# Reordering all five instruction queues of a fused top-k attention and ternary feed-forward layer

## What was changed

The bodies of the work functions stay as they are, except for two waits. The lists of calls on all five queues are rewritten. Nothing is added to or taken from the computation, the buffers or the transfers. Of the long diff, the parts of most weight are below: GpSimd's queue (weight stages, normalization, down-weight loads, output), SyncE's loads, TensorE's opening and its passage from attention to the feed-forward, ScalarE's added wait, and VectorE's passage.

```diff
@@ GpSimd
             def x2_load(c):
                 if c >= 2:
                     e.wait_ge(d_y[c % 2], 16 * (c // 2))
                 else:
+                    e.wait_ge(a_ps, N_PASS)
                     for i in range(2):
                         e.wait_ge(d_x2s[i], 16 * 8)
...
-            clip(37)
-            dt_load(0)
-            ternary_store(36)
...
-            ternary_store(47)
-            for i in range(1, 4):
-                dt_load(i)
...
+            for i in range(45, 48):
+                clip(i)
+            for i in range(45, 48):
+                ternary_store(i)
+            for i in range(0, 4):
+                dt_load(i)
@@ SyncE
-            gu_load(0)
...
+            gu_load(0)
             xr_load(13)
...
+            k_trans(1, 0, 0)
+            k_trans(1, 0, 1)
+            k_trans(1, 1, 0)
+            k_trans(1, 1, 1)
             gu_load(16)
@@ TensorE, the opening
-            trans_xn(0)
-            trans_xn(1)
             col_biases()
-            for i in range(2, 6):
+            for i in range(0, 4):
                 trans_xn(i)
             row_biases(0)
+            qprime(0, 0)
+            trans_xn(4)
+            trans_xn(5)
+            qprime(0, 1)
             trans_xn(6)
             trans_xn(7)
-            qprime(0, 0)
-            row_biases(1)
+            qprime(0, 2)
             trans_xn(8)
             trans_xn(9)
-            qprime(0, 1)
+            row_biases(1)
             trans_xn(10)
             trans_xn(11)
-            qprime(0, 2)
+            qprime(0, 3)
@@ TensorE, from attention to the feed-forward
             trans_p(14)
+            gateup(0, 0, 0)
+            gateup(0, 0, 1)
             attnv(14)
-            for cc in range(3):
-                gateup(0, 0, cc)
             trans_p(15)
+            gateup(0, 0, 2)
+            attnv(15)
             gateup(0, 0, 3)
-            attnv(15)
@@ ScalarE
             def pt_out(t, half=None):
                 if t in PT_AFTER:
                     e.wait_ge(p_av, PT_AFTER[t] + 1)
+                elif t in (4, 5):
+                    e.wait_ge(p_pa, PSA["v", 15, 0] + 1)
@@ VectorE
+            x2_sum(11)
+            ln2_scale(6)
+            top8(14, 1)
+            ln2_out(6)
+            top8(14, 2)
             x2_sum(12)
-            top8(14, 1)
-            top8(14, 2)
             threshold(14)
             mask(14)
             fold(15)
             top8(15, 0)
+            top8(15, 1)
             x2_sum(13)
-            top8(15, 1)
             top8(15, 2)
             threshold(15)
             mask(15)
             x2_sum(14)
-            for cc in range(4):
-                gate_times_up(0, 0, cc)
-            gate_times_up(0, 1, 0)
+            for i in range(0, 3):
+                gate_times_up(0, 0, i)
             x2_sum(15)
```

More of the change, by code:

```diff
@@ L577, in x2_load, with y_store @@
                             ).then_inc(d_x2l[c % 2], 16)
-            x2_load(0)
-            x2_load(1)
-            for c in range(NT - 1):
+            def y_store(c):
                 e.wait_ge(v_y, c + 1)
@@ L584, in _ @@
                             ).then_inc(d_y[c % 2], 16)
-                if c + 2 < NT:
-                    x2_load(c + 2)
+            rstd1(1)
+            ln1_xn(1)
+            rstd1(3)
+            stage_load(0)
+            ln1_xn(3)
+            rstd1(5)
+            ln1_xn(5)
+            wvo_load(0)
+            stage_load(1)
+            rstd1(7)
+            ln1_xn(7)
+            rstd1(9)
+            ln1_xn(9)
+            rstd1(11)
+            wvo_load(1)
+            wvo_load(2)
@@ new lines, in _ @@
+            ln1_xn(11)
+            rstd1(13)
+            wvo_load(3)
+            wvo_load(4)
+            stage_load(2)
+            stage_load(3)
+            wvo_load(5)
+            ln1_xn(13)
+            rstd1(15)
+            wvo_load(6)
+            wvo_load(7)
+            ln1_xn(15)
+            for i in range(4, 34):
+                stage_load(i)
+            clip(0)
+            clip(1)
+            stage_load(34)
+            clip(2)
+            stage_load(35)
+            stage_load(36)
@@ new lines, in _ @@
+            clip(3)
+            ternary_store(0)
+            ternary_store(1)
+            stage_load(37)
+            stage_load(38)
+            clip(4)
+            clip(5)
+            ternary_store(2)
+            stage_load(39)
+            clip(6)
+            ternary_store(3)
+            stage_load(40)
+            rstd_2(0)
+            stage_load(41)
+            clip(7)
+            ternary_store(4)
+            stage_load(42)
+            clip(8)
+            ternary_store(5)
+            rstd_2(1)
@@ new lines, in _ @@
+            stage_load(43)
+            clip(9)
+            clip(10)
+            for i in range(6, 9):
+                ternary_store(i)
+            rstd_2(2)
+            stage_load(44)
+            stage_load(45)
+            clip(11)
+            stage_load(46)
+            rstd_2(3)
+            clip(12)
+            for i in range(9, 12):
+                ternary_store(i)
+            clip(13)
+            ternary_store(12)
+            clip(14)
+            stage_load(47)
+            stage_load(48)
@@ new lines, in _ @@
+            clip(15)
+            stage_load(49)
+            ternary_store(13)
+            rstd_2(4)
+            stage_load(50)
+            ternary_store(14)
+            ternary_store(15)
+            clip(16)
+            stage_load(51)
+            clip(17)
+            clip(18)
+            stage_load(52)
+            stage_load(53)
+            clip(19)
+            ternary_store(16)
+            ternary_store(17)
+            clip(20)
+            rstd_2(5)
+            stage_load(54)
@@ new lines, in _ @@
+            stage_load(55)
+            ternary_store(18)
+            clip(21)
+            clip(22)
+            ternary_store(19)
+            stage_load(56)
+            clip(23)
+            ternary_store(20)
+            stage_load(57)
+            clip(24)
+            rstd_2(6)
+            ternary_store(21)
+            stage_load(58)
+            ternary_store(22)
+            ternary_store(23)
+            stage_load(59)
+            clip(25)
+            stage_load(60)
+            clip(26)
@@ new lines, in _ @@
+            ternary_store(24)
+            ternary_store(25)
+            clip(27)
+            ternary_store(26)
+            stage_load(61)
+            stage_load(62)
+            clip(28)
+            stage_load(63)
+            clip(29)
+            stage_load(64)
+            clip(30)
+            clip(31)
+            ternary_store(27)
+            for i in range(65, 70):
+                stage_load(i)
+            rstd_2(7)
+            rstd_2(8)
+            stage_load(70)
+            stage_load(71)
@@ new lines, in _ @@
+            rstd_2(9)
+            stage_load(72)
+            rstd_2(10)
+            rstd_2(11)
+            stage_load(73)
+            stage_load(74)
+            rstd_2(12)
+            stage_load(75)
+            stage_load(76)
+            ternary_store(28)
+            ternary_store(29)
+            rstd_2(13)
+            ternary_store(30)
+            ternary_store(31)
+            rstd_2(14)
+            stage_load(77)
+            rstd_2(15)
+            for i in range(78, 82):
+                stage_load(i)
@@ new lines, in _ @@
+            clip(32)
+            clip(33)
+            stage_load(82)
+            stage_load(83)
+            clip(34)
+            clip(35)
+            ternary_store(32)
+            ternary_store(33)
+            stage_load(84)
+            stage_load(85)
+            ternary_store(34)
+            clip(36)
+            stage_load(86)
+            ternary_store(35)
+            clip(37)
+            stage_load(87)
+            stage_load(88)
+            ternary_store(36)
+            clip(38)
@@ new lines, in _ @@
+            stage_load(89)
+            clip(39)
+            clip(40)
+            ternary_store(37)
+            ternary_store(38)
+            stage_load(90)
+            stage_load(91)
+            clip(41)
+            clip(42)
+            ternary_store(39)
+            ternary_store(40)
+            stage_load(92)
+            stage_load(93)
+            ternary_store(41)
+            clip(43)
+            stage_load(94)
+            clip(44)
+            stage_load(95)
+            for i in range(42, 45):
+                ternary_store(i)
@@ L587, in _ @@
+            x2_load(7)
+            y_store(6)
+            x2_load(8)
+            y_store(7)
+            y_store(8)
+            x2_load(9)
+            x2_load(10)
+            y_store(9)
+            y_store(10)
+            x2_load(11)
+            x2_load(12)
+            y_store(11)
+            y_store(12)
+            x2_load(13)
+            x2_load(14)
+            y_store(13)
+            y_store(14)
+            x2_load(15)
             e.wait_ge(d_y[0], 16 * 8)
@@ L662, in gu_load @@
```

(334 more changed lines are left out.)

879 lines of the change are left out of this document (298 added, 581 removed).

## The computation

```python
def layer(x):                                   # x: 8 x 2048 x 1024, f32
    n = layernorm(x)
    q, k, v = (n @ W.T + b for W, b in ((Wq, bq), (Wk, bk), (Wv, bv)))
    s = q @ k.T / 32                            # 2048 x 2048 for each sequence
    p = softmax(keep only the 32 largest of each row of s)
    x = x + (p @ v) @ Wo.T + bo
    n = act_quant(layernorm(x))                 # each row rounded to 8 bits
    g, u = n @ ternary(Wg).T, n @ ternary(Wu).T # 1024 -> 4096
    return x + act_quant(silu(g) * u) @ ternary(Wd).T
```

## The kernel as it stood

| | before |
|---|---|
| device time, median of 3 | 1190.98 us |
| span of the profiled execution (slowest core) | 1187.8 us |
| spans of the 8 cores | 1183.5 to 1187.8 us |
| TensorE (PE) busy | 1130.8 us, 95% |
| VectorE (DVE) busy | 622.3 us, 52% |
| ScalarE (ACT) busy | 571.3 us, 48% |
| GpSimd (POOL) busy | 252.9 us, 21% |
| DMA | 227.63 MB, 192 GB/s mean |

### Its profile

How to read it: one execution, slowest core, us unless ns; L and a number is a source line. 1 busy time by engine, 2 the same in 40 slices (tenths; PEclk the granted TensorE clock), 3 DMA queues, 4 the chain that set the end, 5 groups by cost and what they waited for, 6 DMA issues and landing times.

```text
span 1187.8 us, 16799 instructions; the slowest of 8 cores (1183.5 to 1187.8 us)
## 1 busy us (share of the span) xinstructions
PE 1130.8 (95%) x5832; PEld 525.1 (44%) x5832; DVE 622.3 (52%) x906; ACT 571.3 (48%) x561; POOL 252.9 (21%) x326
## 2 busy tenths in 40 slices
PE   6799999999998996899999899999999999999998
PEld 2454444335443443444445344444444444444443
DVE  3818949821599998647884324323335223443211
ACT  1358888634676785747899443502124211215000
POOL 0441011220554565212231543000000000000000
PEclk9899999999998998899999989999999999999999
DMA  9999659533998998999854986575221672213641
GB/s 289 310 199 286 210 191 284 202 107 109 293 279 266 279 268 270 297 292 301 278 179 135 312 265 196 152 155 152 80 71 36 143 177 87 91 37 71 142 107 71
DMA packets 104195, 227.63 MB, mean 192 GB/s; under 512 B 55856, under 2 KB 55856, under 8 KB 91824
## 3 DMA queue, kind: packets, MB, share of 16 engines
q0 software_dynamic: 24976, 137.94, 38.3%
q1 hardware_dynamic: 70976, 72.89, 22.0%
q10 hardware_dynamic: 8160, 15.73, 4.2%
HBM read 188.83 MB, written 29.36 MB: 184 GB/s over the span
## 4 chain that ended last, share of the span: by engine, by line
PE 76%; DVE 8%; issue 7%; DMA 4%; ACT 2%; SPq 1%; POOL 1%; DVEq 0%; ACTq 0%; POOLq 0%
PE psA L944 16%; PE psA L956 16%; PE psA L985 9%; PE psC L985 9%; PE psA L849 5%; PE psC L922 5%; PE psA L886 5%; PE psA L822 4%; DMA xs<-x 3%; PE psA L860 2%; DMA ut<-scr_tu 2%; DVE fh L1781 1%; DVE t L1775 1%; PE psA L889 1%; DVE qinvx L1832 1%
## 5 line engine op out<-in xcount | busy, mean ns | idle before, releaser
L944 PE MATMUL psA<-gt,qx 128*128 128x512 fp8e4 x1024 | 243.6, 381 | 4.9 <-DMA ut<-scr_tu 4.9
L956 PE MATMUL psA<-ut,qx 128*128 128x512 fp8e4 x1024 | 242.5, 380 | 0.5 <-DVE h L1898 0.5
L1350 ACT ACTIVATE sg<-psA,sclg 128x512 f32<-128x512 f32 x128 | 87.5, 685 | 307.1 <-PE psA L944 305.6
L1898 DVE SCALAR_TENSOR_TENSOR h<-psA,sclu,sg 128x512 f32<-128x512 f32 x128 | 95.9, 750 | 227.8 <-PE psA L956 197.3
L944 PEld LDWEIGHTS psA<-gt,qx 128*128 128x128 bf16 x1024 | 99.9, 98 | 124.1 <-issue 7.0
L956 PEld LDWEIGHTS psA<-ut,qx 128*128 128x128 bf16 x1024 | 100.0, 98 | 121.0 <-issue 2.1
L849 PE MATMUL psA<-xn_fm,qx 128*128 128x512 bf16 x512 | 113.1, 379 | 3.0 <-ACT S_sb L1257 2.2
L351 POOL TENSOR_SCALAR stg<-stg,wm,wnm 128x2048 f32<-128x2048 f32 x48 | 104.7, 2181 | 43.6 <-DMA stg<-wd_r 17.2
L985 PE MATMUL psA<-dt,k_fm 128*128 128x512 fp8e4 x512 | 111.2, 379 | 0.0
L985 PE MATMUL psC<-dt,k_fm 128*128 128x512 fp8e4 x512 | 111.2, 379 | 0.0
L1264 ACT ACTIVATE stg<-stg 128x2048 f32<-128x2048 f32 x48 | 91.4, 1904 | 2.2 <-DMA stg<-wg_r 1.5
(11 more groups left out here) (153 smaller groups left out, 1247.1 us busy)
## 6 DMA issues: line engine op xcount, KB each, us to landing
stg<-wg_r POOLq DMA_DIRECT2D x32, 1024.0 KB, 8.1
stg<-wu_r POOLq DMA_DIRECT2D x32, 1024.0 KB, 7.0
stg<-wd_r POOLq DMA_DIRECT2D x32, 1024.0 KB, 9.1
gt<-scr_tg SPq DMA_DIRECT2D x17, 512.0 KB, 6.3
ut<-scr_tu SPq DMA_DIRECT2D x17, 512.0 KB, 8.5
xs<-x SPq DMA_DIRECT2D x16, 512.0 KB, 15.7
x2r<-x SPq DMA_DIRECT2D x16, 512.0 KB, 7.7
scr_x<-x2r SPq DMA_DIRECT2D x16, 512.0 KB, 5.9
```

What stands on the lines that cost most here:

```text
L944: mm = e.matmul(psA[cc % 2][:, 0:512], qx[:, c, ic, :], gt[i][:, ic * 512:(ic + 1) * 512], start=(ic == 0), stop=(ic == NE - 1))
L956: mm = e.matmul(psA[cc % 2][:, 512:1024], qx[:, c, ic, :], ut[i][:, ic * 512:(ic + 1) * 512], start=(ic == 0), stop=(ic == NE - 1))
L1350: e.activation(out=sg[cc % 2][:], in_=psA[cc % 2][:, 0:512], func=AF.Silu, bias=0.0, scale=sclg[:, c:c + 1]).then_inc(a_sg, 1)
L1898: e.scalar_tensor_tensor(out=h[cc][:, oc * 512:(oc + 1) * 512], in0=psA[cc % 2][:, 512:1024], scalar=sclu[:, c:c + 1], in1=sg[cc % 2][:], ...
```

## Measured

Change in run time: -1.3%.

The kernel after takes 1175.31 us (median of 4 runs, 1174.77 to 1177.93) against 1191.15 us before (also 4 runs): 15.8 us less, a ratio of 0.9873 with a 95% interval of 0.9859 to 0.9887. In the profiled executions the slowest core went from 1187.8 to 1174.1 us. The cores, which before ended within 4.3 us of each other, now end between 1162.4 and 1174.1 us. The intervals of the ratios are therefore wide, and where it matters I read stage lengths from the traces, as the median over the cores.

A forecast was written before the change was run, and what follows sets the result against it. TensorE was taken to bound the kernel, busy 95% of the span, with VectorE the limit late in attention. The terms -2 -5 -1 -2 +2 sum to -8 us, giving 1183 us in a range of 1174 to 1192.

The forecast's parts named there:

- Only reordered work around its gaps can move the end: Whole kernel: TensorE is busy 95% of the span and hardly waits after the middle, so only its gaps count.
- Two gate and up products ahead of attnv(14): Attention's end: these, and one more ahead of attnv(15), run while VectorE finishes the last masks; 5 of 19.0 us back.
- The mask chain ends perhaps 1 us sooner: Attention, VectorE: it waits 7.0 us for ScalarE's centred rows; putting those scalings later gains perhaps 1 us.
- The wait for the up weights: TensorE's 4.9 us wait follows a busy queue whose bytes don't change; counted as 0.
- Down-weight loads behind the last store, and column biases first: Down-weight loads queue behind the last ternary store; column biases precede two transposes that had filled a gap; 2 us lost.
- The opening: Kernel start: q' products go between transposes of the normalized input, where TensorE waits 5.0 us for GpSimd; 2 us back.
- 2 us from the clock: Between 400 and 500 us: fewer gaps keep TensorE's clock up; 2 us back of 6.3 us lost at 0.83.
- The risk, queues standing behind waits that came earlier in practice: VectorE's and ScalarE's queues stretch the mask chain, first down product waits for weights: 1200 us; slower given 0.13.

## Review

### Why the prediction was right in its direction and had the gain at half its size

The forecast was 1183 us, a gain of 8 us; the kernel gained 15.8 us and took 1175.31 us, at the low end of the stated range.

The main cause: TensorE's gaps in the attention stage and in group 1 of the feed-forward closed, because its order changed together with the orders of the queues that feed it, GpSimd's loads and clips among them. As medians over the cores, the time from the ninth to the 16th score tile fell from 131.3 to 126.1 us, from there to the gate products of pair 2 of group 0 from 92.2 to 87.1 us, and from group 1 to the first down product from 123.8 to 116.4 us. The last 442.2 us did not change at all. In the second stretch TensorE's new passage and the new orders around it were both needed, and in the third GpSimd's new list and those of TensorE, ScalarE and VectorE: runs with one of the two put back lost most of the gain. For the first stretch no run took the lists apart.

- **"Only reordered work around its gaps can move the end", and after the middle TensorE hardly waits.** The first holds: its busy time stayed at some 1130 us. The second doesn't: group 1 lies behind the middle, from 616 to 742 us, every core waited 2.6 to 4.9 us for up weights there, and it gave 7.4 us. Only from the first down product on do the two kernels run at the same length.
- **Two gate and up products ahead of attnv(14): 5 us.** Right in mechanism, and a little small: with this passage alone put back, the kernel after took 1182.34 us, 7.0 us more, and the stretch to pair 2 grew by 6.4 us. On the slowest core that is 4.9 us of waiting for the residual sum, and 1.7 us because attnv(14) then ran in part at the lower clock (8.57 us instead of 6.91). The 4.5 us for a softmax, which the sum took for the wait of the last transposes, stood ahead of the transposes of row tile 14, the last but one; it is gone too. But the step was argued as if it were TensorE's alone. Put into the kernel before by itself, the passage made it slower, 1197.30 us: the first gate and up weights then landed 11.21 us after their issue, with a 1 MB weight stage issued by GpSimd just before them, and TensorE waited 8.8 us for them. In the new lists that stage is not there and they land in 6.26 us.
- **The mask chain ends perhaps 1 us sooner.** Too small. The stretch from the ninth to the 16th score tile is 5.2 us shorter. VectorE's wait of 7.0 us for centred rows fell to 0.3 us, but it waits elsewhere instead (3.7 us for centred rows at an earlier step, where it was 1.6, and 5.6 us for loaded rows); all its waits between 300 and 435 us fell from 17.4 to 11.2 us on the slowest core, which is about what the stretch lost. With the new orders in the attention stage alone the stretch was as short (126.0 us) and the kernel took 1184.56 us. Which of the moved calls does it wasn't tried.
- **The wait for the up weights: 0, as the queue's bytes don't change.** This is the step that failed. The bytes are the same, their times are not, and how long a load takes goes by what it meets: before, a load of up weights in group 1 took up to 18.1 us, in the kernel after at most 14.8 us. Group 1 gave 7.4 us. Moving one 1 MB load of down weights behind the last store gave 2.6 us of that stretch; the rest needs both halves of the new lists. With only GpSimd's old list put back the stretch was 122.8 us; TensorE did not wait for weights but 5.7 us for ScalarE (1.6 in the kernel after), and ScalarE 22.3 us for clips instead of 8.7. With only the old lists of TensorE, ScalarE and VectorE it was 121.0 us, and the wait for the up weights returned with up to 5.3 us.
- **Down-weight loads behind the last store, and column biases first: 2 us lost.** Wrong for the loads: moving the first of them there cost 0.8 us at the down product and gave back 2.6 us before it, and with all the new lists the down products are not delayed at all. The column biases by themselves were not tried.
- **The opening: 2 us.** Wrong. TensorE's busy time between 30 and 60 us did rise, from 22.71 to 26.73 us, but the first q' products were only drawn forward: from 30 to 120 us it is busy 81.9 us before and 81.8 us after, and the ninth score tile starts at 302.7 us instead of 302.1. With the old opening put back the kernel took 1174.06 us.
- **2 us from the clock.** Too small: by the same arithmetic 450 to 500 us lost 6.3 us before and 41.70 x 0.07 = 2.9 us after, so 3.4 us came back in this stretch alone. In group 1, between 650 and 700 us, 45.08 us at 0.93 became 50.00 us at 1.00, some 3 us more.
- **The risk, queues standing behind waits that came earlier in practice.** It did not come to pass here, but it is real: a mixture of old and new lists in which one load of gate weights stood behind a load that waited for ScalarE waited 12.4 us there and took 1195.65 us.

Not settled: why the cores now differ by 11.7 us where they differed by 4.3. The spread is made in the attention stage: the ninth score tile starts between 300.1 and 305.4 us on the eight cores (before, 300.8 to 302.2), and pair 2 of group 0 between 511.7 and 521.8 us (before, 524.0 to 527.4); behind that it hardly grows. No run isolated what makes it.

### What to carry to other kernels

In a kernel with in-order queues that meet at semaphores, don't price a reordering queue by queue: ask, for each call that is brought forward, what it will wait for at its new place, and what another queue has in flight at that moment. The same passage of TensorE's list was worth 7.0 us with the other queues in the new order and cost some 7 us with them in the old one. A wait for a transfer is not fixed by its bytes; look at who issued what in the microseconds ahead of it.

### What was not expected of the hardware

Of a pair of 512 KB loads issued by SyncE the second landed 6.26 us after its issue with the DMA engines 36% busy in the 10 us around it, and 11.21 us after it with them 95% busy and a 1 MB stage issued by GpSimd 0.7 us ahead of the pair. And a gap of 4.9 us cost 6.6 us, as the product behind the gap had run partly at the lower of the two clock levels, 8.57 us instead of 6.91.
